# Two GNN layers on one core: GpSimd waits for the landing of each unit's five gathers in the second layer

### What is the reference?

```python
h = jnp.maximum(_layernorm(x), 0.0)
x = x + gnn(h, relation_embedding, W1, b1, w2, edge_index, edge_type)   # layer 1
h = jnp.maximum(_layernorm(x), 0.0)
# layer 2
msgs = h[src]
agg = segment_sum(msgs, dst, 100000)
deg = segment_sum(ones, dst, 100000)
x = x + where((deg > 0)[:, None], agg, h)
```

### What does the change do?

Behind the gathers of each unit of the second layer GpSimd waits until the unit's semaphore has the count of the unit's last landing. VectorE has waited for the same count all along.

```diff
                 def gather2(u):
                     wait(pool, L2.nrm, u - XE2 + 1)
                     pool.sem_inc(turns, 1)
                     for k in range(tiles2(u)):
                         j = NU2 * k + u
                         nc.gpsimd.indirect_dma_start(out=xe2_of(u)[:, k, :], out_offset=None, in_=x1_d,
                                                      in_offset=bass.IndirectOffsetOnAxis(ap=idx2[:, j:j + 1], axis=0),
                                                      bounds_check=last_row, oob_is_err=False
                                                      ).then_inc(gathered.sems[u % XE2], 16)
+                    pool.wait_ge(gathered.sems[u % XE2], landed2(u))
```

### What did one profiled run look like?

One profiled execution on the slowest core, in us unless ns is written; L12 is line 12 of the kernel. 1 busy time (PEld: TensorE's weight loads), 2 busy tenths in 40 slices (PEclk: granted clock), 3 DMA queues, 4 the chain that ended last, 5 costly groups with the idle time before them and its releaser, 6 DMA issues.

```text
span 1936.6 us, 35246 instructions
## 1 busy us (share of the span) xinstructions
PE 1538.9 (79%) x11747; PEld 1335.6 (69%) x11747; DVE 1475.0 (76%) x4127; ACT 1357.9 (70%) x3541; POOL 1224.2 (63%) x1042
## 2 busy tenths in 40 slices
PE   1389999999999999999998247676766758577678
PEld 0289999999999999999998135454544545455456
DVE  5459999999999999999998537575665747567577
ACT  0288888888888898888886236575665747567577
POOL 5767777777777777777730566556565665656650
PEclk9799999999999999999999668787877878778879
DMA  3545665665666666656645426465564656656544
GB/s 103 154 109 134 192 167 159 182 179 160 170 175 179 163 165 185 179 160 171 179 132 155 127 56 186 117 171 155 151 171 131 171 139 160 165 136 179 151 133 119
DMA packets 468074, 298.68 MB, mean 154 GB/s; under 512 B 34206, under 2 KB 436744, under 8 KB 467893
## 3 DMA queue, kind: packets, MB, share of 16 engines
q1 hardware_dynamic: 433876, 243.28, 45.6%
q0 software_dynamic: 34016, 53.16, 11.2%
HBM read 206.87 MB, written 104.34 MB: 161 GB/s over the span
## 4 chain that ended last, share of the span: by engine, by line
PE 49%; DVE 18%; another core or an unknown queue 12%; ACT 11%; issue 7%; DMA 0%; POOL 0%; SPq 0%; DVEq 0%; ACTq 0%; POOLq 0%
DVE st L1197 6%; PE c_p L1582 5%; PE t_p L1568 5%; PE c_p L1583 5%; DVE cs L1318 4%; PE c_p L1585 4%; ACT cs L1505 4%; PE t_p L1567 4%; DVE xn L1423 3%; ACT cs L1509 3%; PE y_p L1601 3%; PE t_p L1570 3%; PE t_p L1569 3%; PE y_p L1598 3%
## 5 line engine op out<-in xcount | busy, mean ns | idle before, releaser
L1093 POOL DMA_INDIRECT xe<-in_x,idx_t x516 | 695.8, 1348 | 246.0 <-issue 161.1
L1103 POOL DMA_INDIRECT xe<-x_d,idx x369 | 374.8, 1016 | 240.7 <-issue 138.2
L1505 ACT ACTIVATE cs<-xn,nbias,rstd 128x128 f32<-128x128 f32 x782 | 310.7, 481 | 268.0 <-remote 234.0
L1318 DVE TENSOR_SCALAR cs<-th,plc 128x256 f32<-128x256 f32 (+1 forms) x489 | 155.1, 385 | 257.3 <-remote 224.7
L1488 ACT ACTIVATE an<-xn,nbias,rstd 128x128 f32<-128x128 f32 x783 | 327.2, 484 | 1.0 <-DVE nbias L1231 1.0
L1197 DVE BATCH_NORM_STATS2 st<-xn 128x6 f32<-128x256 f32 x855 | 315.2, 416 | 7.1 <-issue 5.4
L1491 ACT ACTIVATE ae<-xe,nbias,rstd 128x128 f32<-128x128 f32 x522 | 227.0, 485 | 0.0
L1582 PE MATMUL c_p<-w1a,th 128*128 128x129 f32 x1044 | 216.9, 290 | 6.9 <-issue 6.9
L1197 DVE BATCH_NORM_STATS2 st<-xe 128x6 f32<-128x256 f32 x482 | 187.0, 414 | 24.3 <-DMA xe<-x_d,idx 24.3
L1618 PEld LDWEIGHTS c_p<-cs 128*128 128x128 f32 x786 | 117.2, 223 | 127.8 <-issue 106.6
L1618 PE MATMUL c_p<-cs 128*128 128x128 f32 x786 | 127.2, 310 | 98.0 <-issue 85.4
(11 more groups left out here) (195 smaller groups left out, 3668.6 us busy)
## 6 DMA issues: line engine op xcount, KB each, us to landing
xn<-in_x SPq DMA_DIRECT2D x130, 384.0 KB
x_d<-xn SPq DMA_DIRECT2D x130, 384.0 KB
xn<-x_d SPq DMA_DIRECT2D x194, 256.0 KB
out<-xn SPq DMA_DIRECT2D x194, 256.0 KB
plr<-place_d SPq DMA_DIRECT2D x65, 256.0 KB
tyr<-types_d SPq DMA_DIRECT2D x65, 256.0 KB
xe<-in_x,idx_t POOLq DMA_INDIRECT x522
xe<-x_d,idx POOLq DMA_INDIRECT x369
```

The lines of the kernel that those rows point to most:

```text
L1093: nc.gpsimd.indirect_dma_start(out=xe_of(u)[:, e, :], out_offset=None, in_=x, in_offset=bass.IndirectOffsetOnAxis(ap=idx_t[:, j:j + 1], ax ...
L1103: nc.gpsimd.indirect_dma_start(out=xe2_of(u)[:, k, :], out_offset=None, in_=x1_d, in_offset=bass.IndirectOffsetOnAxis(ap=idx2[:, j:j + 1], ...
L1318: last = v.tensor_scalar(sel2[:, u % 2, at:at + n], row2[:, 0:n], plc2[:, j:j + 1], None, ALU.is_equal)
L1505: a(own2_[:, u % 3, g, :], xs2_of(u)[:, g, :], ACT.Relu, bias=nbias[:, j % 2, c:c + 1], scale=rstd[:, j % 2, c:c + 1])
```

### How fast was the old version?

| | before |
|---|---|
| median of 3 runs | 1945.25 us (1940.01 to 1947.33) |
| profiled execution, time / span | 1941.86 / 1936.6 us |
| PE busy | 1538.9 us (79%) |
| DVE busy | 1475.0 us (76%) |
| ACT busy | 1357.9 us (70%) |
| POOL busy | 1224.2 us (63%) |
| first gather of the second layer starts | 1081.2 us |

### What did the forecast say?

Landings were taken to pace the second layer: 1081 + 97 x 8.9 + 7.8 = 1952 us for the last landing, then 28 us of remaining work, a span of 1980 us; predicted 1978 us, range 1930 to 2030 us.

### What happened to the run time?

The edit cost 8.2% of the run time.

The kernel got slower: 2102.12 us against 1944.83 us (medians of 10 runs each), a ratio of 1.0818 with a 95% interval of 1.0800 to 1.0836. The profiled execution has a span of 2099.9 us against 1936.6 us. The forecast, 1978 us, had the direction and less than a quarter of the size. All ratios in this document take fast runs alone, and those of the experiments compare with 19 further runs of the kernel before (median 1949.55 us), of which five slow ones are left out.

What follows compares the result with a forecast made beforehand.

Steps and rivals of the forecast that it cites:

- The pace as a sum: Second layer, per unit: four gather distances of 1.3 us (5.2), a landing of 2.56 us and 0.75 us until the next gather.
- The landing under load: Fifth gather's landing in the second layer's steady state: 0.4 us more beside 256 KB loads and stores, so 8.9 us a unit.
- The stalls: VectorE and ScalarE standing still 11.5 us in about every fourth second-layer unit, 234 us in all: should mostly vanish, bought back.
- The tail: After the last unit's landing at 1952 us: statistics, normalisation, matmuls, addition and store, an estimated 28 us.
- The last step from the sum to the forecast: From the summed span of 1980 us to the predicted 1978 us.
- The way to the other side: Second layer: landing at most 2.5 us, restart 0.3 us, unit 8.05 us, about 1900 us; faster by over 0.5% given 0.2.

### Why the prediction had the direction and missed the size

**The main cause.** GpSimd, the new pacemaker of the second layer, takes 10.17 us a unit for 8.31 us before, because it now waits for the landing of the fifth gather, and this landing collides with the unit's own 1 MB of store and load (512 KB each). With the same wait, and the same transfers issued right behind a landing and not 3 to 4 us later, the kernel took 1948.5 us for 2102.1 us, 0.9999 (0.9978 to 1.0020) of the kernel before. So the loss of the lead by itself, with its stalls gone, is worth nothing either way (8.52 us a unit, 21 us more than before in 97 units, and 17 us less behind the last gather); the slowdown of 8% needs the collision. The lead lost is what lets it count: with the wait moved back by one unit the kernel took 1950.1 us.

**The pace as a sum: right in form.** The prediction set a unit as 5.2 us of gathers, a landing and 0.75 us of restart, and said that this would pace the layer. In the changed kernel's first units, before stores begin, it is just that: first gathers at 1107.18, 1115.61, 1124.12 and 1132.62 us, 8.5 us apart. The restart measured about 0.8 us.

**The landing under load: the step that failed.** The prediction read it as 2.56 us from a unit early in the layer and added 0.4 us for the steady state, with no row behind the 0.4. GpSimd's idle time ahead of a unit grew from about 2.3 us in the first units to 4.02 us behind 1200 us, 1.7 us and not 0.4 us. The rest of the error follows: the unit was forecast at 8.9 us and took 10.17 us, and 97 x 1.27 us = 123 us leads from 1978 us to 2101 us, for 2102 us measured.

The error wasn't in the mean traffic, which is lower after the change than before it (DMA share 0.48 against 0.58 from 1200 to 1850 us). It was in the phase. As soon as landings pace the layer, each landing also releases VectorE's statistics, its addition, the store and the load, always in the same order. In about two units of three the load goes out 3.9 to 4.8 us behind the first gather, in the third 5.3 to 6.3 us, and the fifth gather starts at 5.2 to 5.3 us. In the unit looked at the DMA engines are full from 6 to 8 us behind the first gather, when the fifth one's rows should land. The prediction spoke of loads and stores of 256 KB; a unit has two such DMAs of each. At the 310 GB/s of the full stretches 1 MB is, by estimate, 3.4 us of all DMA engines: that, and not 0.4 us, is the size of what can stand in a landing's way. A term for "beside some traffic" was the wrong kind of term; the two had to be laid out in one unit's time.

The Trainium skill says in "DMA: Bandwidth & Descriptors", section "Issuing engines are not separate DMA queues", that transfers started by SyncE and by GpSimd end up on the same 16 DMA engines and interleave there. The traces agree: with store and load issued 2.4 and 1.3 us ahead of the fifth gather its landing took 4.01 us, and 2.36 us in a unit of the kernel in which they were issued right behind the landing before.

**Mostly the load, as far as is shown.** With a quarter of the loads and all the stores GpSimd's idle time ahead of a unit fell from 4.02 to 2.69 us and the kernel took 1980.8 us (one run); at the changed kernel's end, where only stores are left, it is 2.22 to 2.90 us. The load is also the later of the two, the nearer to the fifth gather. Whether the store would do the same in its place stays open, as no kernel without stores was run.

**The stalls: right that they vanish.** Before, ScalarE stood still for 234 us in the layer in 21 stretches of about 11 us, while TensorE's matmuls came 0.7 to 1.4 us apart; after, there is none. Right too that this time is bought back by GpSimd's pace. How much there was to gain shows with the wait behind every second unit: 1863.2 us, 0.957 (0.955 to 0.959) of the kernel before. There GpSimd pays one landing for ten gathers, and the long stalls stay away as well.

**The tail.** The forecast of 28 us from the last landing to the end was near: the last gather starts at 2071.8 us and the span ends 28.1 us later, so about 25.5 us remain behind its landing. It was not a source of the error. The last step from the sum to the forecast was a slip without weight: the sum gives a span of 1980 us, and a time is some 5 us longer than its span (1941.86 against 1936.6 us before), so 1985 us and not 1978 us would have followed.

**The way to the other side** that the prediction named, a restart of 0.3 us and a landing of 2.5 us, did not come: 0.3 us is the gap between gathers that are already queued, and behind a wait that really waits it was about 0.8 us. In the changed kernel the landing of 2.5 us was there only in the units without a load beside them.

**Still open:** what slows TensorE in the long runs of gathers. The runs show when it happens (runs of twenty gathers: yes, also with a satisfied wait between them; the few runs of fifteen before: yes, but shorter; runs of five and ten with a pause of 2 to 4 us: no stall), and not by which path.

### What carries over to other kernels?

A wait for a landing that is put into the issuing engine can do more than expose one latency: where it sets the pace, as here, it makes that landing the clock of the stage, and the transfers that follow from it then fall at nearly the same phase in every unit. Before pricing it, lay one unit out in time and look which store or load is issued within a few microseconds of the last transfer waited for; a latency read in a quiet stretch can be carried over only if that gap is free. Then compare their bytes at the full rate with the latency. If a pause is wanted, put it where it is rare (behind every second unit) or move the bulk transfers right behind the landing.

### What did the runs show of the hardware?

- An indirect DMA of 128 rows of 512 bytes holds GpSimd for 1.0 us, and the next queued one follows 0.3 us later; behind a wait that was really waited for, the next one starts 0.77 to 0.80 us after the landing.
- Its landing is 2.4 to 2.6 us behind its start where the DMA engines have room, and 3.8 to 5.4 us in 84 of 85 units where a store and a load of 512 KB each are in the way (issued 2.4 and 1.3 us ahead of it in the unit shown). It is as late where the load goes out only just behind the gather's own start (5.3 us behind the first gather: 4.1 to 4.8 us).
- Not expected: slowing the issue of gathers can speed the kernel up. With a pause of about 2.3 us behind every ten gathers the stalls of about 11 us were gone and the time was 4.3% lower, though GpSimd wasn't short of time before and the bytes moved are the same.
